# Causal attention in one fused layer: the chunk of queries taken first is the fourth in place of the third

## Chip, cores and metric

The kernel runs on one core of a Trainium2 chip. The metric is the device time of one execution in microseconds, lower is better. TensorE does the matrix products, VectorE (DVE) and ScalarE (ACT) read its results out of PSUM, GpSimd (POOL) does small side work, SyncE (SP) issues most DMAs.

## What is computed

A layer over x of 4096 rows and 256 columns: layernorm, causal attention with 16 heads of 16, and a feed-forward part in which one of eight experts is chosen.

```python
xn = _layernorm(x)
q, k, v = split(xn @ w_qkv)                      # 16 heads of 16
scores = einsum('bhqd,bhkd->bhqk', q, k) / 4     # causal
out = softmax(scores) @ v @ w_out
ffn = xn @ base_W.T + base_b + ((relu(xn @ Wd + bd)) @ Wu + bu) @ Wc.T + bc
result = x + out + ffn                           # Wd, Wu, Wc of the chosen expert
```

## The kernel before, in words

The stage ahead of attention, layernorm_projections, goes over eight chunks of 512 rows. Per chunk it normalises and transposes x, makes q and k for all heads (four blocks, L839), which ScalarE and VectorE write as two fp16 parts into the four buffers of stage (L683, L793), and makes v (L846). SyncE issues, per chunk: a load of x three chunks ahead, the four stores of stage to DRAM (L622; ScalarE waits for the store of a buffer before it fills it again, one chunk later), and, from the second chunk on, the loads of the previous chunk's keys back from DRAM (load_k, six transfers of 128 KB, L455). Behind the keys of a chunk it also issues load_first_q (six transfers of 128 KB, L484) where that chunk is the one that attention takes first; the queries of the chunk taken second, the eighth, follow in the attention stage. At the end come the loads of the expert's weights, on which a small product (L852) waits.

Attention is cut into 32 items: a chunk of 512 queries times a group of four heads (ORDER, four items a chunk). Item m of chunk qc (counted from 0) has 4(qc + 1) steps, one for each 128 keys; the first four are those of the diagonal, with 512, 384, 256 and 128 queries, the others have all 512. For the third chunk an item has 12 steps, for the fourth 16, for the eighth 32. Each item goes through two passes:

- Row maxima: TensorE makes scores with queries on partitions (maxima, L990, diagonal ones with a mask added at L996) into two slots of s1; VectorE reduces each (L1155). An item has 8(qc + 1) such units, called passes here. Then VectorE splits the maxima into fp16 parts (split_maxima, L1176 to L1187), and SyncE puts them as two more rows beside the item's queries.
- Scores, exponentials and weighing: TensorE makes the scores again, with the maxima subtracted, keys on partitions (scores, L1015, four tiles a step), ScalarE takes the exponential of each (L1089), GpSimd cuts the diagonal (L1126), and TensorE multiplies with v (weigh, L1048). At the end of an item VectorE takes the sums from acc (take_acc, L1193). Every two items VectorE puts a pair back (L1204); when both pairs of a chunk are there, TensorE projects them (L1005) and the rows are stored.

The feed-forward part lies between these as 48 fill pieces (16 of hidden, L1021, and 32 of base, L1029 and L1031, drained by ScalarE at L1094 and L1101).

The order on TensorE is not written by hand. The class Plan runs once while the kernel is built: it keeps a clock for each engine with the durations in Weights, and places one piece after another by when it can begin and when it is due (score, unit, weigh, fill). Fill pieces go where the other pieces would have to wait. The other engines follow the same list. So a change of ORDER makes Plan place everything anew. q_st has 8 slots; the queries of item m are loaded when the scores of item m - 8 are made, so maxima may be some four items ahead.

Of the kernel before, what the change touches and what calls it, by code (L numbers as in the profile page):

```python
# [21 lines left out]
NCH = T // CH  # L22
NT = CH // P
J = 4
NG = HEADS // J
# [17 lines left out]

ORDER = [(qc, g) for qc in [2, *range(NCH - 1, 2, -1), 1, 0] for g in range(NG)]
N_ITEMS = len(ORDER)
N_PAIRS = N_ITEMS // 2
STEPS = [NT * (qc + 1) for qc, _ in ORDER]
START = [sum(STEPS[:n]) for n in range(N_ITEMS + 1)]  # L50
# [22 lines left out]
def pair_chunk(p):  # L73
    return ORDER[2 * p][0]


def first_query(n, pos):

    return pos * P if pos < NT else 0
# [51 lines left out]
class Plan:  # L131
# [21 lines left out]
    def run(self):  # L153
        W, NEVER = Weights, 1e18
        steps = [(n, pos) for n in range(N_ITEMS) for pos in range(STEPS[n])]
        width = [CH - first_query(n, pos) for n, pos in steps]
        passes = deque((m, kc, t, r) for m, (qc, _) in enumerate(ORDER)
                       for kc in [*range(qc), None] for t in range(NT) for r in range(2))
# [307 lines left out]
def load_q(sp, kept, parts_d, n):  # L466
    qc, g = ORDER[n]
    slot = n % Q_SLOTS
    for par in range(2):
        for r, part in enumerate(Q_PARTS):  # L470
            src = parts_d[part * C + g * J * D:part * C + (g + 1) * J * D, qc * CH:(qc + 1) * CH]
            row = par * HALF + r * D
            sp.dma_start(kept.q_st[row:row + D, slot, :, :],
                         src.rearrange("(h two d) t -> two d h t", two=2, d=D)[par]).then_inc(kept.q_in[slot], DMA)


def load_first_q(sp, kept, parts_d, i):

    qc = ORDER[i * NG][0]
    for par in range(2):  # L480
# [800 lines left out]
```

## Time and profile before

| | us |
|---|---|
| median of 3 runs | 1560.77 |
| lowest, highest | 1558.11, 1561.98 |
| the profiled execution | 1556.86 |
| its span, first to last instruction | 1555.1 |

The profiled execution is 3.9 us under the median of the runs. Times in rows are microseconds from the first instruction, unless they are marked ns. The stage ahead of attention takes about the first 118 us of the span. In the timelines a row gives start, duration, engine, line, operation, tiles and count, and in brackets how long the engine was idle just before and what ended it.

### The profile page before, as it was taken

The page shows a single profiled execution, that of the slowest core. Times are in us where ns is not written, and L with a number is a line of the kernel's source. Part 1 is how long each engine was busy: PE and PEld are TensorE (multiplying, and loading weights), DVE is VectorE, ACT ScalarE, POOL GpSimd, SP SyncE. Part 2 cuts the span into 40 slices and gives each one's busy share as a digit, 9 for nine tenths or more (in the row PEclk, how much of TensorE's full clock was granted, in tenths as well). Part 3 has the DMA queues.
Part 4 walks back from the last instruction along what each step waited for, and adds up shares of the span by engine and source line. Part 5 has one row for each costly group of instructions (what it writes and reads, how often), then busy time and mean ns, then how long its engine had stood idle before and what let it go on. Part 6 is the DMA issues. An engine that isn't in the chain of part 4 may idle for free.

```text
span 1555.1 us, 38813 instructions
## 1 busy us (share of the span) xinstructions
PE 1472.2 (95%) x15058; PEld 529.8 (34%) x15058; DVE 1376.2 (88%) x1693; ACT 1244.3 (80%) x2496; POOL 125.4 (8%) x197
## 2 busy tenths in 40 slices
PE   6999899999999999999999999999999999999987
PEld 3655333532232323233232332333323333333433
DVE  5537999889999999989999999999999999999842
ACT  4541888259899989989899988999888988998784
POOL 0002110210000000000000000000000000001122
PEclk9999999999999999999999999999999999999997
DMA  4997100320000000010000000000000001000000
GB/s 144 183 189 143 34 14 12 95 69 1 7 2 7 2 7 4 5 34 1 7 4 5 7 29 7 7 8 2 17 24 7 7 2 34 10 10 7 30 5 25
DMA packets 50176, 46.89 MB, mean 30 GB/s; under 512 B 7494, under 2 KB 49608, under 8 KB 49992
## 3 DMA queue, kind: packets, MB, share of 16 engines
q1 hardware_dynamic: 48762, 43.28, 11.6%
q8 instruction: 122, 2.00, 0.5%
q10 hardware_dynamic: 1234, 1.13, 0.2%
q14 instruction: 58, 0.48, 0.1%
HBM read 27.35 MB, written 16.78 MB: 28 GB/s over the span
## 4 chain that ended last, share of the span: by engine, by line
PE 74%; DVE 13%; ACT 3%; issue 2%; POOL 0%; POOLq 0%; ACTq 0%; DVEq 0%
PE acc L1048 32%; PE s L990 18%; PE s L1015 17%; DVE maxes L1155 11%; ACT probs L1089 3%; PE s L1005 2%; PE s L1029 2%; PE s L996 1%; PE s L1031 1%; DVE mrows L1187 1%; PE s L1021 0%; DVE o_t L1193 0%; DVE negmax L1176 0%; DVE mparts L1181 0%; DVE mparts L1182 0%
## 5 line engine op out<-in xcount | busy, mean ns | idle before, releaser
L1089 ACT ACTIVATE probs<-s 128x512 f32<-128x512 f32 (+3 forms) x2304 | 1168.4, 559 | 160.4 <-PE s L1015 102.3
L1155 DVE TENSOR_REDUCE maxes<-s 128x2 f32<-128x1024 f32 (+3 forms) x1152 | 1223.6, 1123 | 51.9 <-PE s L996 28.0
L1048 PE MATMUL acc<-probs,v_sb 128*17 128x256 f32 (+2 forms) x8704 | 660.4, 382 | 4.6 <-DVE o_t L1193 4.4
L1015 PE MATMUL s<-q_st,k_st 50*128 50x512 f16 (+3 forms) x2304 | 429.7, 369 | 34.1 <-ACT probs L1089 31.7
L990 PE MATMUL s<-k_st,q_st 48*128 48x512 f16 (+3 forms) x2304 | 425.5, 368 | 19.3 <-DVE maxes L1155 14.2
L990 PEld LDWEIGHTS s<-k_st,q_st 48*128 48x128 f16 x2304 | 118.5, 93 | 401.8 <-issue 397.4
L1048 PEld LDWEIGHTS acc<-probs,v_sb 128*17 128x17 f32 x8704 | 153.2, 96 | 258.1 <-issue 208.5
L1015 PEld LDWEIGHTS s<-q_st,k_st 50*128 50x128 f16 x2304 | 111.3, 93 | 256.8 <-ACT probs L1089 225.7
L1126 POOL TENSOR_SCALAR_AFFINE_SELECT probs<-probs 128x512 f32<-128x512 f32 x128 | 81.2, 634 | 1102.4 <-ACT probs L1089 1102.1
L996 PE MATMUL s<-mask,ident_b 64*128 64x128 bf16 x1024 | 71.4, 215 | 0.0
L839 PE MATMUL qk_ps<-late,wqkv 128*128 128x512 f32 x128 | 63.2, 640 | 5.2 <-DVE stage L793 4.0
L793 DVE TENSOR_TENSOR stage<-qk_ps,stage 128x512 f16<-128x512 f32 x32 | 21.5, 687 | 42.4 <-ACT stage L683 42.4
L1193 DVE STREAM_TRANSPOSE o_t<-acc 128x512 f32<-128x512 f32 x32 | 22.6, 706 | 37.8 <-PE acc L1048 37.4
L996 PEld LDWEIGHTS s<-mask,ident_b 64*128 64x128 bf16 x1024 | 49.7, 95 | 16.7
L1101 ACT ACTIVATE feed<-s 128x256 f32<-128x256 f32 x32 | 12.2, 384 | 50.0 <-PE s L1031 46.9
L683 ACT ACTIVATE stage<-qk_ps 128x512 f16<-128x512 f32 x32 | 19.0, 594 | 34.3 <-PE qk_ps L839 24.1
L1005 PE MATMUL s<-w_out,late 128*128 128x256 f32 x128 | 36.6, 415 | 3.5 <-DVE late L1204 2.6
L1133 POOL TENSOR_TENSOR feed<-feed,x_again 128x256 f32<-128x256 f32 x32 | 23.2, 724 | 205.6 <-ACT feed L1101 205.2
L839 PEld LDWEIGHTS qk_ps<-late,wqkv 128*128 128x128 f32 x128 | 25.6, 206 | 32.5 <-issue 26.0
L1029 PE MATMUL s<-wbase,late 128*128 128x256 f32 x128 | 36.4, 407 | 0.1
L1162 DVE TENSOR_TENSOR late<-s,late 128x256 f32<-128x256 f32 x32 | 13.5, 423 | 17.4 <-PE s L1005 16.6
L846 PE MATMUL vb_ps<-wqkv,late 128*128 128x256 f32 x128 | 28.9, 379 | 0.0
(81 smaller groups left out, 327.0 us busy)
## 6 DMA issues: line engine op xcount, KB each, us to landing
qk_parts<-stage SPq DMA_DIRECT2D x32, 256.0 KB, 3.8
k_st<-qk_parts SPq DMA_DIRECT2D x48, 128.0 KB, 6.0
q_st<-qk_parts SPq DMA_DIRECT2D x144, 32.0 KB
x_sb<-in_x SPq DMA_DIRECT2D x8, 512.0 KB, 8.7
x_again<-in_x SPq DMA_DIRECT2D x32, 128.0 KB, 2.2
rest_scratch<-feed SPq DMA_DIRECT2D x32, 128.0 KB, 1.7
late<-rest_scratch SPq DMA_DIRECT2D x8, 512.0 KB, 3.9
out<-late SPq DMA_DIRECT2D x32, 128.0 KB, 1.7
```

The costliest lines, as they stand in the source:

```text
L839: last = mm(qk_ps[:, u % 2, :], wqkv[:, h, u * P:(u + 1) * P], xnT[:, h, c * CH:(c + 1) * CH], start=(h == 0), stop=(h == 1))
L846: last = mm(vb_ps[:, t, 0:C], xnT[:, h, at:at + P], wqkv[:, h, 2 * C:3 * C], start=(h == 0), stop=(h == 1))
L990: last = mm(s1[:, slot + par, 0:n], q_at(SK, par, m, r, t * P, P), k_at(SK, par, 2 * g + r, at, n), start=True, stop=kc is not None)
L996: last = mm(s1[:, slot + par, n - P:n], ident[rows, i, :], mask[rows, i, :], start=False, stop=(i == 1))
L1005: last = mm(s1[:, slot, 0:C], on[:, at, t * P:(t + 1) * P], w_out[:, i, :], start=(i == 0), stop=(i == 1))
L1015: mm(s2[:, (b + par) % SCORE_BANKS, q0:CH], k_at(SM, par, 2 * g + r, kc * CH + i * P, P), q_at(SM, par, n, r, q0, CH - q0), start=True, st ...
L1029: mm(s2[:, b % SCORE_BANKS, 0:C], kept.xnT[:, h, at:at + P], kept.wbase[:, h, :], start=(h == 0), stop=False)
L1048: last = mm(acc[32 * j:32 * j + VW, a:b], v_sb[:, kc * NT + i, g * J + j, :], probs[:, mu % PROBS, j, a:b], start=(pos == 0 and a == q0), ...
L1089: nc.scalar.activation(probs[:, mu % PROBS, j, q0:CH], s2[:, b % SCORE_BANKS, q0:CH], ACT.Exp, scale=scale).then_inc(drained, 1)
L1126: nc.gpsimd.affine_select(out=sq, in_=sq, compare_op=ALU.is_ge, fill=0.0, base=0, pattern=[[0, J], [1, P]], channel_multiplier=-1).then_in ...
L1133: nc.gpsimd.tensor_tensor(feed[:, f % FEEDS, :], feed[:, f % FEEDS, :], x_again[:, f % FEEDS, :], ALU.add).then_inc(feed_ready, 1)
L1155: v.tensor_reduce(out=dst, in_=s1[:, slot:slot + 2, 0:n], axis=AX.X, op=ALU.max).then_inc(s1_read, 1)
```

## The change

One number list changes: the third chunk (index 2) and the fourth (index 3) trade places.

```diff
-ORDER = [(qc, g) for qc in [2, *range(NCH - 1, 2, -1), 1, 0] for g in range(NG)]
+ORDER = [(qc, g) for qc in [3, *range(NCH - 1, 3, -1), 2, 1, 0] for g in range(NG)]
```

Before, the chunks come as 2, 7, 6, 5, 4, 3, 1, 0; now as 3, 7, 6, 5, 4, 2, 1, 0. Items 0 to 3 are those of the first, items 20 to 23 those of the sixth in this list. Three places show what moves.

VectorE at the start of attention, behind the clearing of acc. Before:

```order
L1206 MEMSET acc 128x512
L1155 TENSOR_REDUCE maxes<-s 128x2 x24
L1176 TENSOR_REDUCE negmax<-maxes 128x16
L1181 TENSOR_SCALAR mparts<-negmax 128x2x8
L1182 SCALAR_TENSOR_TENSOR mparts<-mparts,negmax 128x2x8
L1187 STREAM_TRANSPOSE mrows<-mparts 32x32 x4
```

The change:

```order
L1206 MEMSET acc 128x512
L1155 TENSOR_REDUCE maxes<-s 128x2 x32
L1176 TENSOR_REDUCE negmax<-maxes 128x16
L1181 TENSOR_SCALAR mparts<-negmax 128x2x8
L1182 SCALAR_TENSOR_TENSOR mparts<-mparts,negmax 128x2x8
L1187 STREAM_TRANSPOSE mrows<-mparts 32x32 x4
```

Each of the first four items has 32 passes in place of 24. ScalarE in the same stretch, up to its first exponentials (a group of fill pieces is one hidden and two base):

```order
 L1101 ACTIVATE feed<-s 128x256 x2
 L1094 ACTIVATE hT<-s,bdown 64x256
+L1101 ACTIVATE feed<-s 128x256 x2
+L1094 ACTIVATE hT<-s,bdown 64x256
+L1101 ACTIVATE feed<-s 128x256 x2
+L1094 ACTIVATE hT<-s,bdown 64x256
 L1089 ACT_TABLE_LOAD
 L1089 ACTIVATE probs<-s 128x512 x2
```

Two groups of fill pieces more stand ahead of the first score. Between the split of item 3 and the first score of item 4 there are two groups less: 20 pieces in place of 26, and 19 steps in place of 15.5, with 70 passes in both.

SyncE in the stage ahead of attention, from the stores of the fourth chunk on (qk_parts from stage are the stores, k_st the keys, q_st the queries of the first four items, x_sb the load of x):

```order
 L622 DMA qk_parts<-stage 128x2x512 x4
 L455 DMA k_st<-qk_parts 16x8x512 x6
-L484 DMA q_st<-qk_parts 16x8x512 x6
 L594 DMA x_sb<-in_x 128x4x256
 L622 DMA qk_parts<-stage 128x2x512 x4
 L455 DMA k_st<-qk_parts 16x8x512 x6
+L484 DMA q_st<-qk_parts 16x8x512 x6
 L622 DMA qk_parts<-stage 128x2x512 x4
```

The load of the first queries stands one chunk later, behind the keys of the fourth chunk.

ScalarE late, from an item of the sixth chunk in the list to the next kind of item. Before:

```order
L1089 ACTIVATE probs<-s 128x512 x52
L1089 ACTIVATE probs<-s 128x384 x4
L1089 ACTIVATE probs<-s 128x256 x4
L1089 ACTIVATE probs<-s 128x128 x4
L1089 ACTIVATE probs<-s 128x512 x20
```

The change:

```order
L1089 ACTIVATE probs<-s 128x512 x36
L1089 ACTIVATE probs<-s 128x384 x4
L1089 ACTIVATE probs<-s 128x256 x4
L1089 ACTIVATE probs<-s 128x128 x4
L1089 ACTIVATE probs<-s 128x512 x20
```

Sixteen full-width tiles less in an item are four steps less. Between the two ends, from item 6 to item 18, the order on TensorE is the same in both kernels, and again from within item 25 on.

## Rows read from the trace of the kernel before

**Rows 1.** The page, part 1: busy time and share of the span.

```profile
PE 1472.2 (95%) x15058; PEld 529.8 (34%) x15058; DVE 1376.2 (88%) x1693; ACT 1244.3 (80%) x2496; POOL 125.4 (8%) x197
```

**Rows 2.** The page, part 2: busy tenths in 40 slices of 38.9 us.

```profile
ACT  4541888259899989989899988999888988998784
```

**Rows 3.** Windows: stretch, length, busy PE, PEld, DVE, ACT, POOL, clock, DMA, GB/s.

```profile
70.00:75.00 5.00, 5.00 (x17) 3.04 (x16) 4.48 (x20) 3.55 (x12) 0.00 (x0) 1.00 1.15 122
...
80.00:85.00 5.00, 1.83 (x10) 1.27 (x9) 0.69 (x1) 0.99 (x2) 0.00 (x0) 0.82 1.10 337
...
160.00:234.50 74.50, 68.95 (x794) 24.54 (x794) 72.34 (x86) 63.71 (x134) 10.30 (x16) 1.00 0.06 14
...
350.00:375.00 25.00, 25.00 (x266) 7.07 (x264) 25.00 (x24) 23.77 (x45) 0.00 (x0) 1.00 0.01 1
1291.80:1439.20 147.40, 142.41 (x1664) 49.04 (x1658) 138.06 (x179) 128.24 (x254) 12.63 (x20) 1.00 0.05 15
```

**Rows 4.** Timeline ahead of attention: ScalarE's stage copies, SyncE's query load.

```profile
67.26 0.60 ACT L683 ACTIVATE stage<-qk_ps 128x512 f16<-128x512 f32 x1 [1.33 <-PE qk_ps L839]
...
82.80 0.60 ACT L683 ACTIVATE stage<-qk_ps 128x512 f16<-128x512 f32 x1 [5.68 <-DMA qk_parts<-stage]
...
68.07 2.80 SPq L484 DMA_DIRECT2D q_st<-qk_parts  x6
```

**Rows 5.** Timeline of VectorE in the maxima of item 0.

```profile
127.46 3.49 DVE L1155 TENSOR_REDUCE maxes<-s 128x2 f32<-128x1024 f32 x3 [0.59 <-PE s L990]
131.13 1.23 DVE L1155 TENSOR_REDUCE maxes<-s 128x2 f32<-128x1024 f32 x1 [0.18 <-PE s L990]
132.95 3.49 DVE L1155 TENSOR_REDUCE maxes<-s 128x2 f32<-128x1024 f32 x3 [0.59 <-PE s L990]
...
143.88 0.76 DVE L1155 TENSOR_REDUCE maxes<-s 128x2 f32<-128x256 f32 x2 [0.55 <-PE s L996]
...
146.61 1.82 DVE L1155 TENSOR_REDUCE maxes<-s 128x2 f32<-128x768 f32 x2 [0.43 <-PE s L996]
```

**Rows 6.** Timeline of VectorE: the splits of items 0 and 3.

```profile
152.01 0.21 DVE L1176 TENSOR_REDUCE negmax<-maxes 128x16 f32<-128x48 f32 x1
...
152.67 0.84 DVE L1187 STREAM_TRANSPOSE mrows<-mparts 32x32 f16<-32x32 f16 x4
...
234.50 0.21 DVE L1176 TENSOR_REDUCE negmax<-maxes 128x16 f32<-128x48 f32 x1
```

**Rows 7.** Timeline of VectorE: taking sums of items 0, 3, 7, 11, 19, 23.

```profile
191.80 0.69 DVE L1193 STREAM_TRANSPOSE o_t<-acc 128x512 f32<-128x512 f32 x1
...
276.27 0.70 DVE L1193 STREAM_TRANSPOSE o_t<-acc 128x512 f32<-128x512 f32 x1
...
626.79 0.69 DVE L1193 STREAM_TRANSPOSE o_t<-acc 128x512 f32<-128x512 f32 x1
...
884.23 0.69 DVE L1193 STREAM_TRANSPOSE o_t<-acc 128x512 f32<-128x512 f32 x1
...
1291.77 0.72 DVE L1193 STREAM_TRANSPOSE o_t<-acc 128x512 f32<-128x512 f32 x1 [0.16 <-PE acc L1048]
...
1439.24 0.70 DVE L1193 STREAM_TRANSPOSE o_t<-acc 128x512 f32<-128x512 f32 x1
```

**Rows 8.** Timeline of TensorE ahead of attention.

```profile
58.35 3.70 PE L839 MATMUL qk_ps<-late,wqkv 128*128 128x512 f32 x8 [0.84 <-DVE stage L793]
...
73.09 3.62 PE L846 MATMUL vb_ps<-wqkv,late 128*128 128x256 f32 x16
76.54 3.60 PE L839 MATMUL qk_ps<-late,wqkv 128*128 128x512 f32 x8
...
84.18 6.59 PE L839 MATMUL qk_ps<-late,wqkv 128*128 128x512 f32 x8 [3.17 <-DVE stage L793]
90.61 3.62 PE L846 MATMUL vb_ps<-wqkv,late 128*128 128x256 f32 x16
...
101.80 3.62 PE L846 MATMUL vb_ps<-wqkv,late 128*128 128x256 f32 x16
...
116.59 1.08 PE L852 MATMUL tp<-wconv,wup 128*65 128x256 f32 x4 [0.28 <-DMA brow<-in_conv_b]
```

## The prediction

> **What bounds the kernel now.** I read the busy shares first. TensorE is busy 95% of the span, VectorE 88% and ScalarE 80% [rows 1]: three engines near their limit, so what is moved in the program costs what the stretch it moves to has left over. Next the slices. ScalarE is nearly empty in the eighth slice and half empty in the ninth: the gap before the chunk that is taken second (the eighth) can start, since its row maxima take 64 VectorE passes per item. The fourth slice is as empty, since no row maxima exist yet [rows 2]. Then the windows. In the middle of the kernel TensorE and VectorE are both busy 25.00 of 25 us and ScalarE drains 45 tiles [rows 3]; a step is 4 of these, so a full-width step with its two full-width maxima passes costs 25/45 x 4 = **2.22 us**, 1.11 us a pass. In the early stretch VectorE is busy 72.34 of 74.5 us; in the late stretch with the third-last chunk (the fourth, 64 steps) it is 138.06 and TensorE 142.41 of 147.4 [rows 3]. Last, the stage ahead of attention: there ScalarE waited for a DMA store of stage once for 5.68 us and TensorE stood still behind it [rows 4].
>
> **What the change moves.** No instruction is added or removed, by count. Relative to the kernel before, the first four items have 16 steps and 32 maxima passes each in place of 12 and 24, and the four items ahead of the second chunk have 12 and 24 in place of 16 and 32. The instruction orders on TensorE show that between these ends nothing moves (from the third item of the eighth chunk to the third of the fifth chunk the order is the same word for word, shifted by 32 passes and 16 steps), and the last six items are again the same. So the sum has three terms: what 32 full passes and 16 full steps cost at the start, what the same amount gives back late, and what the first load of queries does where it now stands.
>
> **Term 1, the start.** (a) Up to the split of item 0 there are 8 more passes, and with them the planner places 6 more fill pieces (2 hidden, 4 base). Such a group of 4 passes and 3 fill pieces repeats every 132.95 - 127.46 = 5.49 us [rows 5]: 4 passes are 4.7 us of VectorE, the rest is VectorE waiting for TensorE. Two groups: **+11.0 us**. (b) From the split of item 0 to that of item 3 there are 24 more passes and, at the same ratio of two to one, 12 more steps; fill pieces there are 2 in both. At the rhythm of the full stretch 12 x 2.22 = **+26.7 us**. The upper bound comes from this stretch itself: it took 234.50 - 152.01 = 82.5 us for the 72 passes of three items [rows 6], 27.5 each. An item has 8 narrow passes, from 0.38 over 0.91 to 1.23 us [rows 5], about 0.8 on average (an estimate), and splitting, with its 0.84 us of transposes [rows 6], and taking sums (0.69 us [rows 7]) with their small operations are about 2.4 us; so its 16 full passes had (27.5 - 6.4 - 2.4)/16 = 1.17 us each, and 24 of them are +28.1. I take 26.7, because VectorE there is 97% busy and has little idle time that could grow. (c) From the split of item 3 to the first score of item 4 both have 70 passes; the changed kernel has 20 fill pieces in place of 26 and 19 steps in place of 15.5. Two fill groups less is -11.0. The 8 passes of those groups go elsewhere: at the dense pace they cost 8 x 1.11 = 8.9 (net -2.1); if the 3.5 steps set the time, 3.5 x 2.22 = 7.8 plus four lone passes of 1.23, 12.7 (net +1.7). I take -0.2. Term 1: 11.0 + 26.7 - 0.2 = **+37.5 us**, between 35.6 (11.0 + 26.7 - 2.1) and 40.8 (11.0 + 28.1 + 1.7). The wait of ScalarE ahead of the eighth chunk gets shorter by this (fewer fill pieces lie in it), and the one at the very start longer; neither sets the time, VectorE and TensorE do.
>
> **Term 2, what comes back late.** Removed are 16 full steps with 32 full passes. By the full rhythm that is 16 x 2.22 = 35.5. By differences between chunks: the four items of the seventh chunk took 884.23 - 626.79 = 257.4 us, those of the fourth 1439.24 - 1291.77 = 147.5 [rows 7], three columns of keys less, 36.7 each. By the third chunk's own pace where it stands now: three items in 276.27 - 191.80 = 84.5 us [rows 7], four would be 112.6, so 147.5 - 112.6 = 34.9. I take the mean of the first two, **-36.1 us**; bounds -34.9 and, if the late stretch could lose its steps at its own mean of 147.5/64 = 2.30, -36.9. The last six items have the same order as before and stay out of the sum.
>
> **Term 3, the query load ahead of attention.** The load of the first four items' queries is issued behind the keys of their own chunk, so it moves on SyncE's queue from behind the third chunk's keys to behind the fourth's, past an x load, the four stores of the fifth chunk and the fourth chunk's keys. It is six transfers of 128 KB. While keys and queries load, the DMA moves 122 GB/s, and 337 GB/s when x rows and the stores of stage go [rows 3], so such a load of 786 KB takes 6.4 us, an x load 1.6, a store 0.8. Before: queries issued at 68.07, and the x load and the stores of the fifth chunk behind them, so the first store landed when ScalarE restarted at 82.80 [rows 4]. ScalarE's turn would have been 67.26 + 11.2 = 78.5, with 11.2 us the undisturbed period of a chunk (101.80 - 90.61 [rows 8]). The stall of 4.3 us then also took the clock: eight matmuls that take 3.60 us took 6.59 with the granted clock at 1.2 of 2.4 GHz for part of 80 to 85 [rows 3, 8], after TensorE had stood for 3.17 us. In all that chunk's period was 90.61 - 73.09 = 17.5 us, 6.3 lost. After: counting back from 82.80 by store, x load, queries and keys, the third chunk's keys begin to move at 67.6; forward from there in the new order, keys 6.4, x 1.6, four stores 3.2, fourth chunk's keys 6.4, queries 6.4, first store of the next chunk 0.8 ends at 92.4, and ScalarE's turn is at 89.7: a wait of 2.7 us. If stores take 1 us each, 3.8. With the same cost of the clock (6.3 - 4.3 = 2.0) the loss is 5.0 in place of 6.3. It comes one chunk later, with less time to drain the queue before the expert's weights, on which TensorE waited 0.28 us already [rows 8]; I give half a microsecond for that. Term 3: **-0.8 us**, from -3.6 (wait 2.7 and no fall of the clock) to +0.5.
>
> **Sum.** 37.5 - 36.1 - 0.8 = **+0.6 us**. On the profiled execution (1556.86 us, its span 1555.1) that gives 1557.5; the median of the runs is 3.9 us above that execution, so I forecast **1561.4 us**. A measurement of this kernel can tell about 0.3%, 4.7 us, from no change.
>
> **Rivals.** *The late stretch gives more.* If the late stretch is slow because of the step count and not of its item boundaries, the remaining 48 steps run at the full rhythm: 48 x 2.22 = 106.6, 40.9 us back in place of 36.1, sum -4.2; together with the wait at its lower end (2.7, -0.3) and a clock that stays high in the first stage (-2.0) it is -6.5, 1554.3 us. For it: TensorE there is 97% busy but VectorE 94%. Against: the difference between chunks is 36.7, and narrow diagonal steps, which stay, are where engines wait. 0.08. *The early stretch is dearer.* There the fills, ScalarE's start and the maxima compete; if each full pass costs the 1.17 us worked out above, with the upper end of (c) and the late chunk at its early pace (34.9), the sum is 40.8 - 34.9 - 0.8 = +5.1, 1565.9 us, slower. It decides from where the splits of items 0 to 3 stand 36.9 us apart (27.5 + 8 x 1.17; my forecast is 27.5 + 8 x 1.11 = 36.4). For it: VectorE's early idle times. Against: it is already 97% busy. 0.14. *No second fall of the clock.* If TensorE stands shorter than the 3.17 us that preceded the fall, the clock may stay: with a wait of 2.7 term 3 is -3.6 + 0.5 = -3.1 and the sum -1.7, 1559.1 us, within 0.3%. A stand of 0.84 us at 58.35 passed with the next eight matmuls at 3.70 us [rows 8]; the new one, about a microsecond shorter than the old, lies nearer to the old. 0.15. The Trainium skill, TensorE: Matmul & The Clock Gate, section Why this matters for your kernels, holds that time in which TensorE idles between bursts of matmuls takes it to half clock; the slow eight behind the 3.17 us agree, and by the page alone this rival would be the less likely one. *The query load flows at the stores' rate.* At 337 GB/s it takes 786/337 = 2.3 us in place of 6.4, its end lies ahead of ScalarE's turn and no wait is left: term 3 is -6.3, the sum -4.9, 1555.9 us, faster. Against it: queries and keys have one form, and the window in which they alone move has 122 GB/s [rows 3]. 0.03. The Trainium skill, DMA: Bandwidth & Descriptors, section Specifications, asks for at least 512 bytes in a transfer for line rate; the query rows are of 1 KB, so by that rule this rival would hold; the trace doesn't agree.
>
> **How the numbers follow.** Forecast 0.60, clock rival 0.15 (both within 0.3%), late rival 0.08 and fast load 0.03 (faster), early rival 0.14 (slower). Faster 0.11, same 0.75, slower 0.14. The bounds of the terms give -1.3 to +5.9 for attention and -3.6 to +0.5 for the stage ahead; together -4.9 to +6.4; with the edge of the faster rivals cut off and the early rival in, I take -5.4 to +6.2 about the median: 1555.4 to 1567.0.
>
> **What would show it.** First score tile of item 4 (the eighth chunk) later than before by 36 to 39 us; splits of items 0 to 3 about 36.4 us apart; every sum taken in the sixth chunk late by that same constant; the four items of the third chunk, now late, in 111 to 112 us; a single wait of ScalarE for a store of stage, near 90 us in place of 78, of 3 to 5 us. Wrong would be: a shift in the middle of the kernel that grows (then the orders being the same doesn't make times the same), a second DMA wait at the expert's weights over 1 us, or third-chunk items over 29 us each at their late place.

## The result and the profile after

| | before | changed |
|---|---|---|
| median, us | 1561.05 (20 runs) | 1554.78 (20 runs) |
| lowest, highest | 1554.04, 1563.54 | 1550.27, 1563.58 |
| profiled execution | 1556.86 | 1557.17 |
| its span, mean granted clock | 1555.1, 0.988 | 1555.4, 0.986 |

The ratio of changed to before is 0.9966, 95% interval [0.9954, 0.9978]: 5.3 us faster, from 3.4 to 7.2 (the two medians stand 6.3 us apart). In the job of the last experiments it was 0.9956 [0.9938, 0.9973]. The two profiled executions are equally long, so they show where time moved, but not the difference of the medians: that of before is short for its kernel, that of the change long. A comparison needs the other runs too.

First the page of the changed kernel: busy times, and the slices of ScalarE and of the clock.

```profile
PE 1473.9 (95%) x15058; PEld 530.7 (34%) x15058; DVE 1377.2 (89%) x1693; ACT 1244.2 (80%) x2496; POOL 125.3 (8%) x197
ACT  4542788826999889998989998899988889788784
PEclk9999999998999999999999999999999999999998
```

Work and shares are those of [rows 1]; the nearly empty slice of [rows 2] is the ninth now. The tenth slice of the clock shows a fall, which before had not. The stage ahead of attention, timelines of ScalarE and of TensorE (start, duration, engine, line, operation, tiles, idle time before and what ended it):

```profile
77.43 0.60 ACT L683 ACTIVATE stage<-qk_ps 128x512 f16<-128x512 f32 x1 [1.33 <-PE qk_ps L839]
...
91.58 1.22 ACT L683 ACTIVATE stage<-qk_ps 128x512 f16<-128x512 f32 x2 [4.29 <-DMA qk_parts<-stage]
```

```profile
83.25 3.62 PE L846 MATMUL vb_ps<-wqkv,late 128*128 128x256 f32 x16
...
92.96 3.70 PE L839 MATMUL qk_ps<-late,wqkv 128*128 128x512 f32 x8 [1.78 <-DVE stage L793]
96.50 3.62 PE L846 MATMUL vb_ps<-wqkv,late 128*128 128x256 f32 x16
...
111.30 1.08 PE L852 MATMUL tp<-wconv,wup 128*65 128x256 f32 x4 [0.29 <-DMA brow<-in_conv_b]
115.02 0.61 PE L990 MATMUL s<-k_st,q_st 48*128 48x512 f16 x2 [2.64 <-DVE acc L1206]
```

These answer to [rows 4] and [rows 8]. The wait for a store of stage moved one chunk later, as forecast; TensorE stood 1.78 us in place of 3.17, and the eight matmuls behind it took 3.70 us in place of 6.59: no fall of the clock. The period of that chunk is 96.50 - 83.25 = 13.25 us in place of 17.52, and the first maxima score starts at 115.02. Before it started here:

```profile
120.26 0.39 PE L990 MATMUL s<-k_st,q_st 48*128 48x512 f16 x2 [2.59 <-DVE acc L1206]
```

That is **5.2 us gained ahead of attention** in this pair of executions; the experiments show that the 120.26 of before is a late one. Timeline of VectorE in the changed kernel, the splits of items 0, 3 and 4 and the taking of sums of items 19 and 23 ([rows 6], [rows 7]):

```profile
158.96 0.26 DVE L1176 TENSOR_REDUCE negmax<-maxes 128x16 f32<-128x64 f32 x1
...
269.95 0.26 DVE L1176 TENSOR_REDUCE negmax<-maxes 128x16 f32<-128x64 f32 x1
...
351.54 0.37 DVE L1176 TENSOR_REDUCE negmax<-maxes 128x16 f32<-128x128 f32 x1
...
1325.69 0.71 DVE L1193 STREAM_TRANSPOSE o_t<-acc 128x512 f32<-128x512 f32 x1
...
1436.14 0.69 DVE L1193 STREAM_TRANSPOSE o_t<-acc 128x512 f32<-128x512 f32 x1
```

Item 3's split is 35.5 us later than before, 40.7 counted from the first score. In before the split of item 4 stands here:

```profile
316.65 0.36 DVE L1176 TENSOR_REDUCE negmax<-maxes 128x16 f32<-128x128 f32 x1
```

So from the first score to that split the changed kernel takes (351.54 - 115.02) - (316.65 - 120.26) = 40.1 us more. The first exponential of item 4 is 35.3 us late (357.85 against 322.52), a little under the 36 to 39 forecast. Through the middle the shift stays at 33.9 to 35.8; the third chunk late takes 1436.14 - 1325.69 = 110.5 us (forecast 111 to 112), and by item 23 the changed kernel is 3.1 us ahead. The clock rows of two stretches of the changed kernel (columns as in [rows 3]):

```profile
110.00:125.00 15.00, 11.88 (x43) 5.74 (x41) 7.70 (x9) 2.34 (x6) 1.44 (x2) 0.77 1.11 196
350.00:375.00 25.00, 21.89 (x134) 8.26 (x132) 21.70 (x28) 12.03 (x28) 3.98 (x6) 0.80 0.21 69
```

The start of attention and the first scores of the eighth chunk run partly at half clock. From the first score to the split of item 4 the clock is at half for 9.5 us in place of 3.4, and behind 1480 us for 20.5 in place of 17.1, where the changed kernel loses 3.4 us again. This gives the profiled execution back what it had gained.

### The profile page after: what moved, and what is told of

The parts are those of the page before. It is cut to its first block, busy times and chain, and to the rows that moved or that the text cites. A ratio compares the mean times of both kernels' runs of the same rounds, so it can differ in the third digit from the quotient of the medians.

```text
span 1555.4 us, 38813 instructions
## 1 busy us (share of the span) xinstructions
PE 1473.9 (95%) x15058; PEld 530.7 (34%) x15058; DVE 1377.2 (89%) x1693; ACT 1244.2 (80%) x2496; POOL 125.3 (8%) x197
## 4 chain that ended last, share of the span: by engine, by line
PE 74%; DVE 13%; ACT 3%; issue 2%; POOL 0%; POOLq 0%; ACTq 0%; DVEq 0%
PE acc L1048 32%; PE s L990 18%; PE s L1015 17%; DVE maxes L1155 11%; ACT probs L1089 3%; PE s L1005 2%; PE s L1029 2%; PE s L996 1%; PE s L1031 1%; DVE mrows L1187 1%; PE s L1021 0%; DVE o_t L1193 0%; DVE negmax L1176 0%; DVE mparts L1181 0%; DVE mparts L1182 0%
## 5 line engine op out<-in xcount | busy, mean ns | idle before, releaser
L1015 PE MATMUL s<-q_st,k_st 50*128 50x512 f16 (+3 forms) x2304 | 430.5, 369 | 36.7 <-ACT probs L1089 33.9
L990 PE MATMUL s<-k_st,q_st 48*128 48x512 f16 (+3 forms) x2304 | 426.8, 369 | 18.1 <-DVE maxes L1155 12.5
L990 PEld LDWEIGHTS s<-k_st,q_st 48*128 48x128 f16 x2304 | 118.4, 93 | 402.9 <-issue 398.5
L1029 PE MATMUL s<-wbase,late 128*128 128x256 f32 x128 | 36.9, 412 | 0.2
L839 PEld LDWEIGHTS qk_ps<-late,wqkv 128*128 128x128 f32 x128 | 24.5, 198 | 28.5 <-issue 24.6
L1118 POOL TENSOR_TENSOR o_pair<-o_t,l_rec 128x256 f32<-128x256 f32 x32 | 19.8, 620 | 169.0 <-DVE l_rec L1197 169.0
L1162 DVE TENSOR_TENSOR late<-s,late 128x256 f32<-128x256 f32 x32 | 13.6, 424 | 21.6 <-PE s L1005 20.7
```

Of the source, the lines that this page charges most:

```text
L839: last = mm(qk_ps[:, u % 2, :], wqkv[:, h, u * P:(u + 1) * P], xnT[:, h, c * CH:(c + 1) * CH], start=(h == 0), stop=(h == 1))
L990: last = mm(s1[:, slot + par, 0:n], q_at(SK, par, m, r, t * P, P), k_at(SK, par, 2 * g + r, at, n), start=True, stop=kc is not None)
L1015: mm(s2[:, (b + par) % SCORE_BANKS, q0:CH], k_at(SM, par, 2 * g + r, kc * CH + i * P, P), q_at(SM, par, n, r, q0, CH - q0), start=True, st ...
L1029: mm(s2[:, b % SCORE_BANKS, 0:C], kept.xnT[:, h, at:at + P], kept.wbase[:, h, :], start=(h == 0), stop=False)
```

## The experiments

Three places were in question: the query load ahead of attention, the order of chunks in attention, and the granted clock, which the profile holds for one execution but the list of runs for each. The theories that the expectations name: S (and S2, after the first job) puts the gain into waits for DMA and the half clock behind them; rival A puts it into the order in attention.

**One half of the change each.** b_q3 is before with the load moved alone:

```diff
-                        if ORDER[i * NG][0] == c - 1:
+                        if (3 if i == 0 else ORDER[i * NG][0]) == c - 1:
```

> The kernel before (third chunk first) with only one thing of the change done: the load of the first four items' queries is issued behind the keys of the fourth chunk, not of the third. Theory S (the gain of the change is made in the stage ahead of attention): the wait of ScalarE for a store of stage near 78 us goes and one of about 3 us comes near 88 us, the first maxima score starts 4 to 5.3 us earlier than in before (120.26), the time is 4 to 5 us under before. Rival A (the gain is that of the order of chunks in attention, the stage differs by chance): within 1.5 us of before.

a_q2 is the changed order with the load left at its old place. The queries of the fourth chunk are not written there yet, so its first four items compute with those of the third: the sizes are the same, the result is not the layer's.

```diff
-    qc = ORDER[i * NG][0]
+    qc = 2 if i == 0 else ORDER[i * NG][0]
...
-                        if ORDER[i * NG][0] == c - 1:
+                        if (2 if i == 0 else ORDER[i * NG][0]) == c - 1:
```

> The changed kernel (fourth chunk first), but the load of the first queries stands where it stood before, behind the keys of the third chunk; it takes the third chunk's queries, since those of the fourth are not written yet, so the first four items compute with queries of another chunk (same sizes). Theory S: the stage is that of before again (a wait of ScalarE of 5 to 6 us near 78 us, first maxima score at 120 us), and the time is within 1.5 us of before. Rival A: still 5 us under before.

Both were run again beside the changed kernel in a later job.

> Once more the kernel before with the load of the first queries one chunk later, to narrow its interval and to stand beside the changed kernel in one job. Theory S2: 4 to 5 us under before, within 1.5 us of the changed kernel. Rival A: within 1.5 us of before.

> Once more the changed kernel with the load of the first queries at its old place (items 0 to 3 compute with the third chunk's queries). Theory S2: 0 to 2 us under before. Rival A: 4 to 6 us under before.

> The changed kernel itself, beside the others in one job. Theory S2: 4 to 6 us under before, as far as the kernel before with the moved load, since the order in attention costs about nothing (0 to +1). Rival A: the gain is there, but that of the kernel before with the moved load is under 1.5 us.

| kernel | order | load behind keys of | ratio to before, two jobs | mean of all runs, us | mean granted clock |
|---|---|---|---|---|---|
| before | third first | third chunk | 1 | 1560.3 (84) | 0.9846 |
| b_q3 | third first | fourth | 0.9982 [0.9960, 1.0004]; 0.9978 [0.9965, 0.9992] | 1556.3 (22) | 0.9865 |
| a_q2 | fourth first | third | 0.9988 [0.9979, 0.9997]; 0.9982 [0.9967, 0.9996] | 1558.3 (24) | 0.9857 |
| changed | fourth first | fourth | 0.9966 [0.9954, 0.9978]; 0.9956 [0.9938, 0.9973] | 1554.3 (26) | 0.9875 |

The load alone gives 2.8 and 3.4 us, less than the 4 to 5 of theory S, and the order alone 1.9 and 2.8, more than the 1.5 and 2 at which that theory ended and less than the 4 to 6 of rival A. Rival A as a whole falls: the first interval of a_q2 ends at 3.3 us under before. Theory S lies inside all four intervals. But both intervals of a_q2 lie below before, by at least 0.5 us, so the order gives something too; which half gives more the intervals don't tell. By the ratios the two parts add up to the whole within the intervals. The means over all jobs have the same form: 4.0, 2.0 and 6.0; taken against before in their own job they scatter: 4.4 and 2.9 for the load, 0.6 and 2.4 for the order, 5.7 and 6.7 for both.

The last column tells what kind of gain it is. Over the 84 runs of before the time falls by 1.30 us for each 0.001 of granted clock, from 1563.6 on average at 0.983 (25 runs) to 1550.0 at 0.992 (2 runs); a single run lies some 2.1 us off that line, and three of 1567.6 to 1573.1 us, at 0.983 to 0.985, lie far above it and stay unexplained. So of the load's 4.0 us in the means 0.0018 x 1.30 = 2.4 go with the clock and 1.6 are there at equal clock; of the order's 2.0 us 1.4 go with the clock and 0.6 don't; of the whole, 3.7 and 2.3. These splits are estimates, worked out from a slope; they were not measured one by one.

The profile of b_q3, ScalarE and TensorE:

```profile
89.98 1.31 ACT L683 ACTIVATE stage<-qk_ps 128x512 f16<-128x512 f32 x2 [3.99 <-DMA qk_parts<-stage]
```

```profile
91.36 3.70 PE L839 MATMUL qk_ps<-late,wqkv 128*128 128x512 f32 x8 [1.48 <-DVE stage L793]
...
113.21 0.39 PE L990 MATMUL s<-k_st,q_st 48*128 48x512 f16 x2 [2.54 <-DVE acc L1206]
```

The wait stands where the changed kernel has it, shorter than before's 5.68, with the matmuls at full clock, in the old order of chunks. So the move of the load is enough for it. The first score comes 7.0 us earlier than in before, more than the 4 to 5.3 expected. The profile of a_q2, ScalarE:

```profile
80.86 0.60 ACT L683 ACTIVATE stage<-qk_ps 128x512 f16<-128x512 f32 x1 [4.56 <-DMA qk_parts<-stage]
...
136.56 0.74 ACT L1101 ACTIVATE feed<-s 128x256 f32<-128x256 f32 x2 [7.71 <-DMA rest_scratch<-feed]
```

The old wait is back, but it costs less than in before. TensorE over the same place, a_q2 and then a_q2_again:

```profile
82.23 3.95 PE L839 MATMUL qk_ps<-late,wqkv 128*128 128x512 f32 x8 [2.05 <-DVE stage L793]
...
115.80 0.39 PE L990 MATMUL s<-k_st,q_st 48*128 48x512 f16 x2 [2.44 <-DVE acc L1206]
```

```profile
81.63 5.35 PE L839 MATMUL qk_ps<-late,wqkv 128*128 128x512 f32 x8 [2.77 <-DVE stage L793]
...
116.55 0.61 PE L990 MATMUL s<-k_st,q_st 48*128 48x512 f16 x2 [2.67 <-DVE acc L1206]
```

The first score comes at 115.80 and 116.55, not at the 120 that theory S expected. With the load at its old place it stood at 115.8 to 120.3 in these three executions, with the load behind the fourth chunk's keys at 112.9 to 115.0 in five (the changed kernel twice, b_q3 twice, a_def): 3.5 us between the means, where before and the changed kernel alone show 5.2. (b_def is left out of this: its first matmul starts at 22.12 us in place of before's 11.40.)

There is a second wait that I had not read: early in attention ScalarE waits for stores of feed, which sit in the queue behind the eighth chunk's keys and queries. Before had it too, at 3.13 us:

```profile
137.77 0.72 ACT L1101 ACTIVATE feed<-s 128x256 f32<-128x256 f32 x2 [3.13 <-DMA rest_scratch<-feed]
```

It goes with the place of the load, not with the order: it stands in all three of those executions with the load at the old place (2.40 us in a_q2_again) and in none of the five with it behind the fourth chunk's keys, in either order.

**The wait taken away, the load left.** b_buf is before with stage doubled (the cut lines carry the new index to the stores and to VectorE).

```diff
-        stage = sb("stage", [P, 4, 2, CH], F16)
+        stage = sb("stage", [P, 8, 2, CH], F16)
...
-                    wait(act, parts_out[u], c * DMA)
+                    wait(act, parts_out[u + 4 * (c % 2)], c // 2 * DMA)
```

> The kernel before with the load of the first queries at its old place, but stage doubled from four to eight buffers, so that ScalarE waits for a store of two chunks ago. Theory S2 (the change gained by the wait for a store of stage and by the half clock behind it): no wait of ScalarE for stage near 78 us; since the DMA queue holds the same bytes, TensorE waits for the expert's weights 1 to 3 us in place of 0.28; first maxima score at 112 to 116 us against 120.26; 3 to 6 us under before, some 5 us less time at half clock a run. Rival A: no difference. Rival B (the place of the query load matters for what comes later, not for stage): no difference either.

0.9956 [0.9932, 0.9979], 6.9 us. Its timeline of TensorE over the old place:

```profile
75.66 3.60 PE L839 MATMUL qk_ps<-late,wqkv 128*128 128x512 f32 x8
...
79.96 3.60 PE L839 MATMUL qk_ps<-late,wqkv 128*128 128x512 f32 x8
...
109.43 1.08 PE L852 MATMUL tp<-wconv,wup 128*65 128x256 f32 x4 [0.33 <-DMA brow<-in_conv_b]
112.97 0.39 PE L990 MATMUL s<-k_st,q_st 48*128 48x512 f16 x2 [2.46 <-DVE acc L1206]
```

No wait, no slow matmuls, the first score 7.3 us earlier than before; the expert's weights cost 0.33 us, not the 1 to 3 I had feared. With order and place of the load as before, this is as large as the whole change: the buffer wait is a cause of time, not a mark of something else. ScalarE's wait for the stores of feed is gone too. The mean granted clock of its seven runs was 0.9861, that of before beside it 0.9847, which makes (0.9861 - 0.9847) x 2 x 1560 = 4.4 us less at half clock in a run, about the 5 expected; but seven runs between 0.982 and 0.991 don't fix such a difference.

**The load later still.** a_q4 and a_q5 are the changed kernel with 4 and 5 in place of the number in the condition.

> The changed kernel with the load of the first queries one chunk later still, behind the keys of the fifth chunk. Theory S: no x load is left in the queue by then, so the wait for a store of stage shrinks from 3.1 us (seen in the changed kernel) to about 1 us, one chunk later; first maxima score at 113.5 to 115.5 us against 115.02; time 0 to 2 us under the changed kernel, so about 6 to 7 under before. Rival A: as the changed kernel. Possible loss: the expert's weights queue behind the load and TensorE waits for them 1 to 2 us in place of 0.29.

> The changed kernel with the load of the first queries behind the keys of the sixth chunk. Theory S: no wait for a store of stage is left, but the expert's weights now queue right behind it: TensorE waits 2 to 4 us for them at the small product ahead of attention; first maxima score at 113 to 117 us; time within 2 us of the changed kernel. Rival A: as the changed kernel.

0.9970 [0.9958, 0.9982] and 0.9975 [0.9965, 0.9985], within the interval of the changed kernel: no further gain. Timelines of TensorE, a_q4 and then a_q5:

```profile
102.24 3.70 PE L839 MATMUL qk_ps<-late,wqkv 128*128 128x512 f32 x8 [1.04 <-DVE stage L793]
110.08 1.08 PE L852 MATMUL tp<-wconv,wup 128*65 128x256 f32 x4 [0.68 <-DMA brow<-in_conv_b]
113.33 0.61 PE L990 MATMUL s<-k_st,q_st 48*128 48x512 f16 x2 [2.18 <-DVE acc L1206]
```

```profile
113.30 1.97 PE L852 MATMUL tp<-wconv,wup 128*65 128x256 f32 x4 [4.18 <-DMA brow<-in_conv_b]
117.34 0.61 PE L990 MATMUL s<-k_st,q_st 48*128 48x512 f16 x2 [2.08 <-DVE acc L1206]
```

The bytes are the same, and here the wait changes its name: at the fifth chunk's place TensorE stands 1.04 us for stage and 0.68 for the expert's weights, at the sixth's 4.18 us for the weights alone.

**The queue relieved.** a_def and b_def load the eighth chunk's keys and queries during attention; by their profiles this was 88 and 64 us behind the first score, not the 60 and 30 that the expectations name. a_late and b_late do this for all keys behind the first-taken chunk, and put the query load where no keys stand beside it. b_late has 3 in place of the 4 in the condition and `later = {25: 3, 33: 4, 49: 5, 57: 6, 73: 7, 80: 8}`. a_late:

```diff
-                    load_k(sp, kept, parts_d, c - 1)
+                    if c - 1 <= ORDER[0][0]:
+                        load_k(sp, kept, parts_d, c - 1)
...
-                        if ORDER[i * NG][0] == c - 1:
+                        if (4 if i == 0 else ORDER[i * NG][0]) == c - 1:
...
-            load_k(sp, kept, parts_d, NCH - 1)
-            for i in range(Q_SLOTS // NG):
-                if ORDER[i * NG][0] == NCH - 1:
-                    load_first_q(sp, kept, parts_d, i)
+            later = {33: 4, 41: 5, 49: 6, 65: 7, 75: 8}
             for k, u in enumerate(UNITS):
+                if k in later and later[k] < NCH:
+                    load_k(sp, kept, parts_d, later[k])
+                elif k in later:
+                    load_first_q(sp, kept, parts_d, 1)
```

> The changed kernel with only the second half of that: keys and queries of the eighth chunk are loaded some 60 us into attention, not at its start; the stage ahead of attention as in the changed kernel. Theory S2: ScalarE no longer waits for the stores of feed in any run; this wait was absent in the profile of the changed kernel and 7.7 us in that with the load at its old place, so 0 to 3 us under the changed kernel. Rival A: no difference.

> The kernel before with the keys and queries of the eighth chunk loaded some 30 us into attention. Theory S2: the 3.1 us wait of ScalarE for the stores of feed at 138 us goes; the wait for stage near 78 us stays; 1 to 4 us under before. Rival A: no difference.

> The changed kernel with the DMA queue relieved: keys of chunks behind the fourth are loaded during attention (behind item 0's and item 1's rows of maxima), the first queries behind the sixth chunk's stores of stage with no keys beside them, the eighth chunk's queries in attention too. Theory S2 (what the change gained lies in waits for DMA ahead of attention and in its first 20 us, and in the low clock behind them): no wait for stage at all, first maxima score at 112.5 to 113.5 us, no wait of ScalarE for the stores of feed; 3 to 5 us under the changed kernel, so 8 to 10 under before. Rival A (the order in attention made the gain): within 1.5 us of the changed kernel.

> The kernel before (third chunk first) with the same relief. Theory S2: with the waits gone the order of chunks is left alone, and by the stretches of the traces that hold no fall of the clock (start to split of item 3 +39.5, +28.5 of it for items 1 to 3, -0.6 to item 4, -35.9 late) this kernel should be 1 to 4 us faster than the changed kernel with the same relief, so 10 to 13 under before. Rival A: it is 4 to 5 us slower than that kernel.

| kernel | ratio to before | mean of runs, us | mean granted clock |
|---|---|---|---|
| a_def | 0.9962 [0.9944, 0.9980] | 1555.4 (12) | 0.9866 |
| b_def | 0.9970 [0.9943, 0.9997] | 1558.0 (12) | 0.9869 |
| a_late | 0.9933 [0.9905, 0.9962] | 1550.7 (7) | 0.9883 |
| b_late | 0.9943 [0.9917, 0.9969] | 1552.1 (12) | 0.9874 |

a_late is the fastest kernel of the study, 10.5 us under before (from 5.9 to 14.8), and b_late 8.9 (from 4.8 to 13.0), with no change of order at all. The start of attention, TensorE, a_late and then b_late (their code is two lines longer here, so L992 is L990 and L1178 is L1176):

```profile
111.59 0.39 PE L992 MATMUL s<-k_st,q_st 48*128 48x512 f16 x2 [2.08 <-DVE acc L1208]
```

```profile
111.33 0.39 PE L992 MATMUL s<-k_st,q_st 48*128 48x512 f16 x2 [2.08 <-DVE acc L1208]
```

The two start alike, and neither waits for DMA on ScalarE behind 60 us, so they compare the orders with little of DMA in them. The splits of items 4 and 15 in a_late, then in b_late:

```profile
346.87 0.37 DVE L1178 TENSOR_REDUCE negmax<-maxes 128x16 f32<-128x128 f32 x1
...
1062.63 0.33 DVE L1178 TENSOR_REDUCE negmax<-maxes 128x16 f32<-128x96 f32 x1
```

```profile
309.17 0.36 DVE L1178 TENSOR_REDUCE negmax<-maxes 128x16 f32<-128x128 f32 x1
...
1025.57 0.33 DVE L1178 TENSOR_REDUCE negmax<-maxes 128x16 f32<-128x96 f32 x1
```

From the first score to the split of item 4 the new order takes (346.87 - 111.59) - (309.17 - 111.33) = 37.4 us more, and through the middle 1062.63 - 1025.57 = 37.1. Both had 6.8 us at half clock in the early stretch, so this difference holds at equal clock. My second theory, which had read +39.5 from the profile of the changed kernel and so expected b_late 1 to 4 us ahead of a_late, is not borne out: b_late's mean is 1.4 us behind, 1.1 of which go with the clock by the slope above. The intervals of the two overlap, and a lead of b_late by 1 us is not excluded. a_def is not told apart from the changed kernel; b_def lies 4.7 us under before by the ratio and 3.4 by the means of their job, with a wide interval. The deferral of the eighth chunk alone is not settled.

## Why the prediction was wrong

The forecast was +0.6 us, no change; measured are -5.3. The median lies 0.6 us below the range. The miss has two parts: the load, forecast at -0.8, gave -2.8 and -3.4 (b_q3), and the order, forecast at +1.4 by terms 1 and 2, gave -1.9 and -2.8 (a_q2). The first is explained below; the second, the larger of the two by these ratios, is in part open.

- **Term 3, the query load: the step that failed.** The wait itself was right: ScalarE's turn came at 77.43 + 11.2 = 88.6 and it began at 91.58, 3.0 us (forecast 2.7 to 3.8), in the place that was named. What it costs was wrong. I charged all of it to TensorE, the same 2.0 us of half clock as before on top, and half a microsecond for the expert's weights: a loss of 5.0 and 0.5. TensorE's period of that chunk was 13.25 us against the undisturbed 11.19, a loss of 2.1; the clock did not fall, and the weights cost 0.29 us, what they had cost. Behind it stands a misreading of before: of its 6.3 us, 6.59 - 3.60 = 3.0 were the slow eight matmuls and 3.3 the stand, not 2.0 and 4.3, since TensorE stands about a microsecond less than ScalarE waits (3.17 for 4.3, 1.78 for 3.0). So even the lower bound of the term, -3.6, kept that microsecond. And 6.3 was one execution: the four with the load at the old place (before, a_q2, a_q2_again, b_def) lost 1.5 to 6.3 us in that chunk, 3.8 on average, the five with it behind the fourth chunk's keys 1.4 to 2.1, on average 1.8. Averaged so, the term is -2.0 and not -0.8; with the wait for the stores of feed, which the sum did not hold, it comes near the ratios of b_q3.
- **The chance of a fall of the clock.** I had given the case without one 0.15, from two stands, 0.84 us without and 3.17 with a fall. The runs add 1.04, 1.48, 1.78 and 2.05 without, and 2.77 with. The forecast also took the Trainium skill, TensorE: Matmul & The Clock Gate, section Why this matters for your kernels, to speak of any time in which TensorE idles between bursts of matmuls; its row warns of idle gaps beyond a certain length only, so it did not make the case without a fall the less likely one. These stands, short ones without a fall and long ones with it, agree with the row.
- **Terms 1 and 2, the order in attention.** Forecast +37.5 and -36.1. Without the DMA waits, and at equal clock, term 1 measured 37.4 (a_late against b_late). In the changed kernel against before it was 40.1, with 6.1 us more at half clock in it, which by 1.30 us for 0.001 of the clock, or 3.1 us at half clock, are 2.6 us (an estimate). Term 2 is the shift of item 19, 33.9, down to -3.1 at item 23: -37.0. The third chunk late took 110.5 us. Both sums were right to 1 us, term 1 in part by luck: part (b) was 28.5 in place of 26.7 (the splits of items 0 to 3 stand (269.95 - 158.96)/3 = 37.0 us apart, beyond the 36.9 from which I had let the early rival decide), and part (c) made up for it, 81.6 us in place of 82.2 with 3.4 us at half clock in it that the old order did not have, so about -2 at equal clock (an estimate) in place of -0.2. The early rival was right on the place and on the pace, but its price did not come to the end, and the late rival's 40.9 was 37.0.
- **The rival with the query load at the stores' rate** fell: the wait of 3.0 us was there, which a load of 2.3 us could not have left.
- **What the sum didn't hold.** Terms 1 and 2 say +1.4, their stretches at equal clock +0.4, and the order alone gave -1.9 to -2.8. About 1.4 us of it goes with the granted clock averaged over a run (0.9846 to 0.9857). The sum took the clock from one execution and set the median 3.9 us above it as if that distance belonged to both kernels. It doesn't: the clock's share of a run differs between kernels, and with 1.30 us per 0.001 it is as large as the effect forecast.

Which falls of the clock the new order avoids is open in part. Windows of b_q3_again show four in the middle and late part of its profiled execution; that of the changed kernel in the same job (after_again, second fence) has one, at the place in the program of the third of them:

```profile
479.00:484.00 5.00, 4.78 (x42) 1.12 (x42) 3.40 (x5) 2.98 (x7) 1.26 (x2) 0.66 0.02 3
554.00:559.00 5.00, 4.92 (x46) 1.35 (x48) 3.66 (x5) 2.79 (x7) 1.26 (x2) 0.66 0.02 5
1199.00:1204.00 5.00, 4.65 (x45) 1.51 (x48) 3.37 (x5) 1.85 (x4) 0.62 (x1) 0.66 0.00 0
1332.00:1337.00 5.00, 4.77 (x53) 1.91 (x54) 1.72 (x4) 3.49 (x8) 0.62 (x1) 0.66 0.01 3
```

```profile
1231.00:1236.00 5.00, 5.00 (x50) 1.39 (x44) 3.53 (x5) 2.00 (x4) 0.62 (x1) 0.66 0.00 0
```

The instructions of the middle are the same in both, some 31 to 35 us apart in time. One execution of each could be chance, but fourteen are kept. Between 400 and 1480 us the six of the old order (before, both b_q3, b_buf, b_def, b_late) have 2, 1, 4, 3, 4 and 0 falls, all at these four places of the program; of the eight of the new order seven have one and a_def has none. At the eighth chunk's start it is the other way round. There the new order's clock is lower in every one of its traces. Between 270 and 400 us, before and then the changed kernel:

```profile
270.00:400.00 130.00, 123.96 (x1036) 50.88 (x1034) 119.38 (x126) 77.81 (x155) 16.15 (x23) 0.99 0.17 52
```

```profile
270.00:400.00 130.00, 123.14 (x1036) 47.12 (x1034) 119.66 (x124) 79.48 (x162) 16.41 (x24) 0.95 0.15 45
```

That is 3.4 to 10.2 us at half clock in the old order and 10.2 to 13.6 in the new. So the new order loses clock where the eighth chunk begins and gets it back later; these traces balance almost, and don't show where the 0.001 of the mean comes from. The second wait, ScalarE for the stores of feed, is no part of the order's gain, as it goes with the place of the load.

## What to carry to other kernels

Where a program order is changed, look at every load whose place hangs on that order, also in the stage ahead, and follow the bytes through the queue to the next buffer that waits for it; here that gave 2.8 and 3.4 us, and the reordering of 576 steps 1.9 and 2.8; a doubled buffer or loads moved out of the crowded stretch paid as much or more than both. Moving a load within that stretch left about 2 us of waiting in a_q4 and 4 us in a_q5 under another name; it went where the buffer was doubled (b_buf) or bytes left the stretch (a_late, b_late). Read the loss at the engine that bounds the stretch, not at the one that waits for the buffer: here the two differed by a microsecond. And price a stall of TensorE in two cases, with and without a fall of the clock, and compare kernels by many runs, not by one profiled execution.

## What the runs showed of the hardware

Stands of TensorE of 1.04, 1.48 and 1.78 us left the eight matmuls behind them at 3.70 us; behind 2.05 us they took 3.95 at full granted clock, behind 2.77 us 5.35 and behind 3.17 us 6.59, both partly at half clock. The mean granted clock of whole runs of one and the same kernel ranged from 0.981 to 0.994, and on the line through its 84 runs its time from about 1565 to 1548 with it. In one fused kernel where TensorE is busy 95% of the span, that was the largest part of the spread from run to run (71% of the variance).
